# Token loads in halves, an earlier pair of mask loads, and a separate pass for the squared deviations

**Profile.** One profiled execution on the slowest core, in us unless ns is written; L12 is line 12 of the kernel. 1 busy time (PEld: TensorE's weight loads), 2 busy tenths in 40 slices (PEclk: granted clock), 3 DMA queues, 4 the chain that ended last, 5 costly groups with the idle time before them and its releaser, 6 DMA issues.

```text
span 2104.2 us, 27934 instructions; the slowest of 8 cores (2076.1 to 2104.2 us)
## 1 busy us (share of the span) xinstructions
PE 1948.0 (93%) x10562; PEld 1018.1 (48%) x10562; DVE 760.8 (36%) x1537; ACT 535.0 (25%) x1401; POOL 81.0 (4%) x154
## 2 busy tenths in 40 slices
PE   0679799999999999789999998999999999999896
PEld 0557686444444444344564444444446444444342
DVE  6546334423134258656065365100005132101055
ACT  0213122111111133433412345221110111111144
POOL 2000000000000000000000000000000000000000
PEclk9889899999999999899999999999999999999998
DMA  9993998755498757885758886545414898749786
GB/s 153 170 171 63 154 153 141 143 97 100 83 152 148 165 170 217 226 181 132 181 117 203 209 217 178 125 98 102 83 40 128 212 236 242 177 83 206 175 266 229
DMA packets 84084, 332.89 MB, mean 158 GB/s; under 512 B 9456, under 2 KB 44272, under 8 KB 63600
## 3 DMA queue, kind: packets, MB, share of 16 engines
q0 software_dynamic: 21600, 167.47, 48.2%
q1 hardware_dynamic: 23184, 132.16, 18.9%
q10 hardware_dynamic: 39168, 31.47, 4.8%
HBM read 416.74 MB, written 81.79 MB: 237 GB/s over the span
## 4 chain that ended last, share of the span: by engine, by line
PE 70%; DMA 16%; DVE 7%; ACT 3%; issue 2%; another core or an unknown queue 1%; DVEq 0%; ACTq 0%; POOL 0%; SPq 0%; POOLq 0%
PE ps L759 65%; DMA misc<-x 8%; DMA stga<-evs 3%; PE ps L736 3%; PE ps L771 2%; DMA ring<-bw 2%; DVE xT L1100 2%; DVE bst L1104 2%; DMA misc<-wt 1%; DVE misc L1096 1%; DMA ring<-wtn 1%; PE ps L723 1%; ACT ps L883 1%; ACT evs L881 1%; ACT junk L810 1%
## 5 line engine op out<-in xcount | busy, mean ns | idle before, releaser
L759 PE MATMUL ps<-ring,xT 128*128 128x512 bf16 (+1 forms) x8064 | 1627.4, 362 | 46.0 <-ACT ps L883 20.8
L759 PEld LDWEIGHTS ps<-ring,xT 128*128 128x128 bf16 x8064 | 795.3, 99 | 847.1 <-issue 67.7
L881 ACT ACTIVATE evs<-ps 128x512 bf16<-128x512 f32 (+1 forms) x272 | 148.2, 545 | 1147.8 <-PE ps L759 513.3
L759 PE MATMUL ps<-misc,xT 128*128 128x257 bf16 (+1 forms) x1024 | 175.2, 331 | 22.1 <-DMA xT<-xp 11.6
L939 DVE TENSOR_REDUCE msum<-reg 128x2 f32<-128x2048 bf16 x52 | 118.3, 2284 | 109.7 <-DMA reg<-mk 109.7
L883 ACT ACTIVATE ps<-ps 128x512 f32<-128x512 f32 (+1 forms) x288 | 155.9, 541 | 0.0
L964 DVE TENSOR_SCALAR ring<-ring,bm 128x512 bf16<-128x512 bf16 (+1 forms) x264 | 74.1, 358 | 219.1 <-DMA ring<-wtw 197.0
L759 PEld LDWEIGHTS ps<-misc,xT 128*128 128x128 bf16 x1024 | 101.7, 100 | 91.9 <-issue 22.9
L1130 DVE COPY sst<-ps 128x28 f32<-128x28 f32 x16 | 3.0, 185 | 319.8 <-PE ps L736 319.8
L810 ACT ACTIVATE junk<-misc,sst 128x1024 bf16<-128x1024 f32 x64 | 73.5, 1148 | 171.7 <-DMA misc<-x 149.3
L1200 DVE TENSOR_SCALAR misc<-xT,sst 128x2048 f32<-128x2048 bf16 x16 | 20.5, 1283 | 266.3 <-DMA y<-misc 266.0
(11 more groups left out here) (107 smaller groups left out, 621.5 us busy)
## 6 DMA issues: line engine op xcount, KB each, us to landing
ring<-bw POOLq DMA_DIRECT2D x29, 2048.0 KB, 16.9
misc<-x SPq DMA_DIRECT2D x64, 512.0 KB, 10.1
ring<-wtw POOLq DMA_DIRECT2D x15, 2048.0 KB, 20.4
reg<-mk POOLq DMA_DIRECT2D x56, 512.0 KB, 7.6
y<-misc SPq DMA_DIRECT2D x24, 1024.0 KB, 11.4
xT<-xp POOLq DMA_DIRECT2D x16, 1024.0 KB, 82.1
xT<-stga SPq DMA_DIRECT2D x16, 1024.0 KB, 9.6
x1s<-xT SPq DMA_DIRECT2D x16, 1024.0 KB, 12.1
```

The source lines that it names most:

```text
L759: ins = pe.matmul(b[:, 0:ow], lhsT(t, k), w[:, (k - k0) * sw:(k - k0) * sw + ow], start=(k == 0), stop=(k == KC - 1 and not low))
L881: sc.activation(out, p, AF.Copy, accum_out=acol[:, col:col + 1])
```

**Starting point.**

| | before |
|---|---|
| median of 3 runs | 2099.17 us (2097.83 to 2111.33) |
| profiled execution, its own time | 2105.78 us |
| its span on the slowest core (core 1) | 2104.2 us |
| spans of the 8 cores | 2076.1 to 2104.2 us |
| TensorE matmul busy | 1948.0 us (93%) |
| VectorE busy | 760.8 us (36%) |
| ScalarE busy | 535.0 us (25%) |
| chain that ended last: TensorE, DMA, VectorE, ScalarE | 70%, 16%, 7%, 3% |

**Task.**

```python
def layer(x, W, mask, base_W, gate_W, lora_A, lora_B):        # x: 16384 x 4096
    block = mask.reshape(128, 32, 128, 32).sum(axis=(1, 3)) > 0
    Wm = W * repeat32x32(block)
    x = x + layernorm(layernorm(x) @ Wm.T)
    h = layernorm(x)
    base = h @ base_W.T
    top2 of (h @ gate_W.T) -> softmax -> gates                  # 28 experts
    lora = sum over experts of gate * 2 * (h @ lora_A.T) @ lora_B.T   # rank 8
    return x + layernorm(base + lora)
```

**Modification.** The loads of a token tile are issued as two transfers of 2,048 columns each. Mask pieces 8 and 9 are issued ahead of tiles 14 and 15, pieces 10 and 11 behind them, and ScalarE sums the four at other evictions. The 64 squares move: they run one by one behind evictions 58 to 121, from the fourth block on, on quarters of x loaded for them alone into two buffers at the end of `misc`; `between` loads the quarters of x again, and its VectorE part waits for that load itself. SyncE issues the loads for the squares ahead of all others.

```diff
-SQUARES = {121: [0, 1], 122: [2, 3], 123: [4], ...
-           157: [32], 158: [33], ... 188: [63]}
-SQUARES_TH = {2: [30, 31]}
+SQUARES = {58 + n: n for n in range(4 * NT)}
...
+    def vx(n):
+        return misc[:, SLOT + (n % 2) * 2048:SLOT + (n % 2 + 1) * 2048].bitcast(F32)
...
             def token_rows(t):
                 if 8 <= t < 12:
                     wait_mask(g, 2 * (t - 8) + 1)
-                g.dma_start(slot(t), xp_ap[t * 128:(t + 1) * 128, :]
-                            ).then_inc(s_x[t], 16)
+                for h in range(2):
+                    z = slice(2048 * h, 2048 * (h + 1))
+                    g.dma_start(slot(t)[:, z], xp_ap[t * 128:(t + 1) * 128, z]
+                                ).then_inc(s_x[t], 16)
...
-            for t in range(2, NT):
+            for t in range(2, NT - 2):
                 token_rows(t)
-            mask_of(8, 4)
+            mask_of(8, 2)
+            token_rows(NT - 2)
+            token_rows(NT - 1)
+            mask_of(10, 2)
             columns(2)
...
                 if n == 0:
                     what, m = CNT.item_free[LAST_MISC]
                     sy.wait_ge(free_sem[what], m)
+                    sy.wait_ge(c_xv, 4 * NT)
...
+            sy.wait_ge(c_nm, 1)
+            for n in range(4 * NT):
+                t, c = n // 4, n % 4
+                if n >= 2:
+                    sy.wait_ge(c_xv, n - 1)
+                sy.dma_start(vx(n), x_ap[t * 128:(t + 1) * 128,
+                                         c * 1024:(c + 1) * 1024]
+                             ).then_inc(s_vx[n % 2], 16)
             between(G0, 6)
             between(G1, 5)
...
-                    pe.wait_ge(s_x[t], 16)
+                    pe.wait_ge(s_x[t], 32)
...
-                sc.wait_ge(s_xr[b], 16 * (uses + 1))
-                sc.activation(junk[:], xr(n), AF.Square, bias=S("nm0", n // 4),
+                wait_use(sc, s_vx, n)
+                sc.activation(junk[:], vx(n), AF.Square, bias=S("nm0", n // 4),
                               accum_out=S("xv", n)).then_inc(c_xv, 1)
...
-            after = {1: [6, 7], CNT.mm_of["a", 0, 15]: [8, 9],
-                     CNT.mm_of["a", 0, 15] + 1: [10], CNT.mm_of["a", 0, 15] + 2: [11]}
+            after = {1: [6, 7], CNT.mm_of["a", 0, 14]: [8], CNT.mm_of["a", 0, 15]: [9],
+                     CNT.mm_of["a", NW, 13]: [10], CNT.mm_of["a", NW, 15]: [11]}
...
                 for c in range(4):
                     n = 4 * t + c
+                    b, uses, _ = XR[n]
+                    v.wait_ge(s_xr[b], 16 * (uses + 1))
                     vf(v.tensor_scalar(xr(n), xr(n), S("mrA", t), None,
                                        ALU.add))
```

More of the change, by code:

```diff
@@ L253 @@
 FIRST_UNIT = units_of("a", JA[0])
-SQUARES = {121: [0, 1], 122: [2, 3], 123: [4], 124: [5], 125: [6, 7], 126: [8],
[9 rows of a table removed]
-SQUARES_TH = {2: [30, 31]}
+SQUARES = {58 + n: n for n in range(4 * NT)}
 def host_layouts(W, mask, baseW, gateW, loraA, loraB):
@@ L438, in build @@
     s_xr = [sem(f"s_xr{i}") for i in range(6)]
+    s_vx = pair("s_vx")
     s_x1w = pair("s_x1w"); c_tg = sem("c_tg")
@@ L801, in squares @@
             def squares(n):
-                b, uses, _ = XR[n]
                 if n == 0:
@@ L857, in _ @@
                         u += 1
-                    for n in SQUARES_TH.get(t, []):
-                        squares(n)
                 elif kind == "h":
@@ L902, in _ @@
                             mask_sums(q)
-                        for n in SQUARES.get(m, []):
-                            squares(n)
+                        if m in SQUARES:
+                            squares(SQUARES[m])
         @block.vector
```

**Forecast.** The prediction took TensorE to bound the kernel almost everywhere, so only its waits could be won. It summed 2099 - 24 (token stage) - 18 (blocked evictions) + 5 (late weights or evictions) = 2062 us, range 2035 to 2092.

**After the run.** New time over old: 0.9852, so faster.

| | before | after |
|---|---|---|
| median | 2102.92 us (2097.83 to 2111.33) | 2074.03 us (2072.97 to 2074.81) |
| ratio, 95% interval | | 0.9852 (0.9822 to 0.9882) |
| profiled execution, its own time | 2105.78 us | 2074.09 us |
| its span on the slowest core | 2104.2 us (core 1) | 2072.5 us (core 5) |
| TensorE matmul busy | 1948.0 us | 1934.9 us |

A forecast was written before the change was run, and what follows sets the result against it.

The forecast's parts named there:

- Token stage: While tokens load, stores beside them hold ScalarE; half-size token packets free it: 24 us won, between 4 and 31.
- about half: Token stage: with token packets of half the size, a store gets through in about half the time (20.84 to 26.22 us before).
- The loss in the token stage: From 94.95 to about 169 us, six tiles in 74 us that TensorE could do in 42: some 31 us lost.
- the tokens limit the stage after the change: Token stage, ScalarE out of the way: tokens set the pace; two mask pieces before the last tiles cost some 6 us.
- Earlier masks: Third block's weights, end of token stage: earlier mask sums let them start 3 to 4 us sooner, besides the evictions' gain.
- Blocked evictions: Where squares waiting for x hold ScalarE's evictions, TensorE waits 19.1 + 6.3 us; moving them returns 18 of 25 us.
- Late weights or evictions: Between about 320 and 740 us, 33.5 MB of x read again, DMA busy 0.67: 5 us charged.
- ScalarE's own stalls: 320 to 740 us: ScalarE blocks at many squares, some 50 us lost, stores slow, about 2125 us; slower by over 1%: 0.08.

**Why the prediction was right, and where its terms were off.**

The direction was right, and both gains came by the mechanisms that the forecast named. The main cause of the measured 28.9 us is the token stage, the work while the tokens come in: 21.4 of the 31.7 us between the two profiled executions. Moving the squares added less, because the loads of x that they now need took back about two thirds of what the move gave. That the sum came near is in part luck. By the traces the kernel with the squares moved won 34.3 us where they had blocked evictions (18 forecast), and lost 25.5 us where their loads now run (5 forecast). These two misses nearly cancel.

**Token stage, forecast 24 us: 21.4 us, by the mechanism that was named.** The forecast said that ScalarE was held by its own stores beside the token loads, and that packets of half the size would let them through. The stores' median time fell from 24.1 to 9.1 us, ScalarE's waits for them between 59 and 235 us fell from 61.2 us to none, and the third block began at 207.95 us instead of 229.38. With the tiles whole again and the rest of the change in place it began at 229.81 us, and the kernel took 0.9927 of the time before instead of 0.9852. With tiles cut into two transfers of whole rows, stores took 19.0 us and the block began at 225.05 us, so it is mainly the length of the rows that counts. The stores gained more than the "about half" of the forecast. The Trainium skill, page "DMA: Bandwidth & Descriptors", section "Queues, rings and completion order", states that a DMA engine goes round the queues and drains a whole packet of one before it turns to the next. The three store times, 24.1, 19.0 and 9.1 us beside packets of 6.8, 6.1 and 3.6 KB, agree with it in direction; that the packet of the Trainium skill, of several descriptors, is the one that the profile counts is shown by no run here. The same page of the Trainium skill, section "Rules for kernel authors", advises against two transfers to disjoint partition halves. The cut by rows, which brought 4.3 of the 21.4 us, agrees.

**The loss in the token stage was read too high, and TensorE sets its pace, not the tokens.** The forecast counted six tiles in 74 us and a loss of 31 us. Six is the count by ScalarE's evictions, two to a tile; TensorE did seven tiles between 93.70 and 168.57 us. Three of its eight rows before (there is one such row a tile):

```profile
93.70 0.22 PE L709 MATMUL ps<-misc,ones 128*128 128x128 bf16 x1
...
131.81 0.27 PE L709 MATMUL ps<-misc,ones 128*128 128x128 bf16 x1 [4.42 <-DVE misc L1023]
...
168.57 0.22 PE L709 MATMUL ps<-misc,ones 128*128 128x128 bf16 x1 [2.39 <-DVE misc L1023]
```

At the 7.18 us a tile that it reached after the change they take 50.3 us, so only some 24.6 us could be won there. The forecast also had the tokens limit the stage after the change. But TensorE did ten tiles from 86.9 to 158.7 us, 7.18 us each, without waiting, and behind them only tile 14 was waited for (4.6 us), one of the two that the mask pieces had been put ahead of. The stretch of 120 to 170 us also ran at a granted clock of 0.97, where it had been 0.84 with TensorE waiting between tiles. The 24 us were near the measured 21.4 with a loss that was too high and a pace that was wrong, so this too is partly luck.

**Earlier masks, forecast 3 to 4 us: nothing that the runs resolve.** With the masks and their sums back in their old place the kernel took 0.9856 of the time before, as against 0.9852, and the third block began at 206.54 us, no later than with the change. The wait for the weights was 3.9 us longer (16.04 against 12.17), but the wait of 4.6 us for tile 14 was gone. The intervals of the two ratios are some 0.3% (6 us) to either side, so the times alone wouldn't show a gain of 3 us; it is the traces that show the exchange.

**Blocked evictions, forecast 18 of 25 us: all 25.4.** TensorE waited 19.1 + 6.3 us for ScalarE between 700 and 1320 us; after the change it did not wait for ScalarE there at all. With the squares back in their old place the waits came back, 24.3 us of them before 1100 us. The gain is larger than the waits: from the first transposes of row tiles to the second gate logits TensorE took 735.7 us before (841.34 to 1577.08) and 701.4 after (845.44 to 1546.83), 34.3 us less. The clock had fallen with them: it was 0.94 between 750 and 940 us and 0.98 between 1100 and 1310 us before, and 1.00 in both after.

**Late weights or evictions, forecast 5 us: 28.8 us of waits. This is the step that failed.** The forecast read a DMA share of 0.67 and a TensorE that never waits, between 420 and 750 us, as room for 33.5 MB more (the share was 0.83 between 300 and 420 us, where some of the loads ran too). But a stage without waits doesn't show how much slack it has, and here it was 3 us: the timeline of VectorE before has the weights in question masked at 682.06 + 4.29 = 686.35 us, and that of TensorE takes them up at 689.39 us.

```profile
682.06 4.29 DVE L964 TENSOR_SCALAR ring<-ring,bm 128x512 bf16<-128x512 bf16 x16 [11.13 <-DMA ring<-wtw]
```

```profile
689.39 13.98 PE L759 MATMUL ps<-ring,xT 128*128 128x512 bf16 x64
```

The same masking after the change; TensorE takes these weights up at 691.70 us, after a wait of 20.83 us:

```profile
687.26 4.29 DVE L969 TENSOR_SCALAR ring<-ring,bm 128x512 bf16<-128x512 bf16 x16 [11.59 <-DMA ring<-wtw]
```

The chain that ends there starts when TensorE frees a ring slot and GpSimd issues the next weights, with mask pieces behind them: at 552.28 us before, at 529.27 us after. It took 134.1 us before (552.28 to 686.35) and 162.3 us after (529.27 to 691.55), 28.2 us more. Of these 3 us were slack. TensorE lost the other 25 us, 23.65 us of them in waits and the rest at a lower clock (0.96 in this stretch, 1.00 before). From the third block to those transposes it took 612.0 us before and 637.5 after, 25.5 us more. Delays early in the chain had more to spare: before the change GpSimd waited 6.41 us for TensorE at 607 us, in the middle of it. With 62 of the 64 loads left out, while the squares still run, the chain took 135.9 us (533.77 to 669.71), the waits there vanished and the kernel went to 0.9740 of the time before. The second reading of x thus costs 1.1%, about 24 us, by delay of the masks (9.7 us a piece instead of 7.1) and of the weights. The forecast feared ScalarE's own stalls as well. They came (201 us of waiting for x in 300 to 760 us), but TensorE did not wait for ScalarE there. What it is in the shared path of the transfers that slows the mask loads was not tried.

The remaining 5.13 us of the 28.8, at 984 us, are a wait for weights that VectorE masks between its row passes. They are not due to those loads, since 4.1 us stayed without them. With the squares in their old place TensorE had no such wait. In the trace after, VectorE waits 14.8 us for a store of `x1s` just ahead of this masking; whether another order of VectorE's work would remove the wait was not tried.

**The sum.** By the timed kernels, the halves are worth 0.75% (0.9927 to 0.9852, 16 us) and the moved squares 0.57% net (0.9909 to 0.9852, 12 us): about 36 us for the move without its loads (0.9909 to 0.9740) less the 24 us of the loads. The intervals are 0.3 to 0.4% to either side of each ratio, so a difference of two is good to some 7 to 10 us only. The traces give the finer numbers, 21.4 us and 34.3 less 25.5 us, but from one execution each.

**What to carry to other kernels.**

In this kernel a small store that had to pass beside a long queue of bulk loads was slowed by the length of the rows that those loads move; shorter rows, not more transfers, let it through. Before new traffic is put where nothing waits, measure how long before its use each load of that stage is ready: a stage without any wait had 3 us to spare here, and a busy share averaged over the stage didn't show it. Work that blocks an in-order engine can be moved to where nothing waits for that engine, but count what its data cost if they have to be read a second time beside a tight chain: here 24 of 36 us.

**What the runs showed of the hardware that was not expected.**

- A store of 64 KB beside a full load queue took 24.1 us with packets of 6.8 KB, 19.0 us with 6.1 KB and 9.1 us with 3.6 KB. Halving the rows cut it to 0.38 of its time, while the rate of the moved bytes hardly changed (169 and 168 GB/s between 95 and 165 us).
- Where TensorE's short waits between tiles were filled, its granted clock was higher too (0.84 before, 0.97 after, between 120 and 170 us). Of the 24.6 us lost on seven tiles before, 16.4 us were waits and most of the rest slower matmuls (4.9 to 5.7 us for a group of 32 instead of 3.7).
